# A transformer layer on eight cores: order of the weight loads and of the first key groups in the first stage

## The diff under test

The two loads of the key weights (1152 KB each as stored in bf16) become five, one for each key group, and the weights lie in DRAM and in the buffer group by group. Each of the first three is issued once one of x tiles 0, 1 and 2 has landed, the last two once tile 3 has, the first two pieces of the query weights once tile 6 has, and the other ten once tile 7 has. In the order of work, tiles 4 to 7 no longer come ahead of block 0's key groups: key groups 0 and 1, tile 4, group 2, tile 5, group 3, tile 6, group 4, tile 7, and then block 1's key groups.

```diff
-    seq = [("T", n, 0) for n in range(8)] + kv(0) + kv(1)
+    seq = [("T", n, 0) for n in range(4)] + mixed(kv(0), 4, (1, 2, 3, 4)) + kv(1)
...
-        sWa = sem("sWa")
+        sWk = [sem(f"sWk{k}") for k in range(KVC + 1)]
...
                 if kind == "kv":
-                    e.wait_ge(sWa, 32)
-                    lhs, pitch, col = wkva_bf, KVOUT, oc * 128
+                    e.wait_ge(sWk[oc], 16)
                     m = 64 if oc == KVC else 128
+                    lhs, pitch, col = wkva_bf, m, oc * DC * 128
...
-            hk = DC * KVOUT // 2
-            for k in range(2):
-                e.dma_start(out=wkva_bf[:, k * hk:(k + 1) * hk], in_=wkva_d.ap()[:, k * hk:(k + 1) * hk]).then_inc(sWa, 16)
+            def key_weights(oc):
+                cols = slice(oc * D, min((oc + 1) * D, DC * KVOUT))
+                e.dma_start(out=wkva_bf[:, cols], in_=wkva_d.ap()[:, cols]).then_inc(sWk[oc], 16)
+
+            for n in range(3):
+                e.wait_ge(sXld[n], 16)
+                key_weights(n)
+            e.wait_ge(sXld[0], 32)
+            key_weights(3)
+            key_weights(4)
+            e.wait_ge(sXld[0], 48)
             for oc in range(QLC):
+                if oc == 2:
+                    e.wait_ge(sXld[1], 48)
                 e.dma_start(out=wqa_bf[:, oc * D:(oc + 1) * D], in_=wqa_d.ap()[oc]).then_inc(sWq[oc], 16)
...
-                                     .transpose(1, 0, 2).reshape(128, -1)),
+                                     .transpose(1, 0, 2)),
...
+    wk = weights["wkva"]
+    weights["wkva"] = np.concatenate([wk[:, :, c:c + 128].reshape(128, -1) for c in range(0, wk.shape[2], 128)], axis=1)
```

## What the kernel has to compute

```python
xn = _layernorm(x)
q_latent = xn @ Wqa                     # 2048 -> 1536
kv_comp = xn @ Wkva                     # 2048 -> 512 + 64
c_kv, k_pe = kv_comp[..., :512], kv_comp[..., 512:]
k_pe = _apply_rope(k_pe, cos, sin)
...
x = x + attn @ Wo
x = x + (_silu(xn2 @ w_gate.T) * (xn2 @ w_up.T)) @ w_down.T
```

## Where the time went without the edit

| | before |
|---|---|
| median of 3 runs | 4439.61 us (4439.27 to 4747.76) |
| profiled execution, its own time | 4438.88 us |
| span of the slowest core (5) in the profile | 4437.3 us, granted clock 0.986 |
| core 4 | 4434.0 us, granted clock 0.986 |
| the other six cores | 4405.5 to 4412.3 us, granted clock 0.992 to 0.993 |
| TensorE (PE) matmul busy, core 5 | 4249.4 us, 96% of the span |
| VectorE (DVE), ScalarE (ACT), GpSimd (POOL) busy | 1815.8, 1072.8, 200.9 us |
| PE busy in 0 to 20, 20 to 40, 40 to 60, 60 to 80, 80 to 100 us | 1.86, 1.86, 5.59, 3.91, 20.00 us |
| busy share of the DMA engines in the same five stretches | 0.86, 1.00, 1.02, 1.00, 0.65 |

### Its profile

The page is one execution under the profiler, slowest core; times in us unless marked ns, Lnnn a source line. Parts: engine busy times, 40 slices in busy tenths (PEclk is TensorE's granted clock), DMA queues, the critical chain, the costliest instruction groups (busy, mean ns, idle before and its releaser), DMA issues.

```text
span 4437.3 us, 60694 instructions; the slowest of 8 cores (4405.5 to 4437.3 us)
## 1 busy us (share of the span) xinstructions
PE 4249.4 (96%) x20816; PEld 1992.3 (45%) x20816; DVE 1815.8 (41%) x3230; ACT 1072.8 (24%) x1362; POOL 200.9 (5%) x339
## 2 busy tenths in 40 slices
PE   3998998999999899999999999999999999999999
PEld 2444334444444344444444444444444444444444
DVE  4225456666666433224224224224234334234233
ACT  2323115888888623000000000000000000000000
POOL 0000110000000000000000000000000000000000
PEclk9999789999999999999999999999999999999999
DMA  8374220000001762643543643646744644634632
GB/s 201 96 143 130 71 76 6 22 21 20 21 20 28 181 231 40 100 78 57 95 76 58 97 74 58 98 73 144 137 90 72 107 88 74 98 67 66 99 64 95
DMA packets 108837, 374.43 MB, mean 84 GB/s; under 512 B 10368, under 2 KB 55552, under 8 KB 81664
## 3 DMA queue, kind: packets, MB, share of 16 engines
q0 software_dynamic: 43488, 227.82, 31.6%
q1 hardware_dynamic: 58144, 136.43, 9.9%
q10 hardware_dynamic: 6912, 6.29, 0.4%
HBM read 545.88 MB, written 52.43 MB: 135 GB/s over the span
## 4 chain that ended last, share of the span: by engine, by line
PE 87%; DVE 5%; DMA 3%; issue 2%; ACT 2%; SPq 0%; DVEq 0%; ACTq 0%; POOL 0%; POOLq 0%
PE psW L618 20%; PE psW L623 20%; PE bank L638 15%; PE psW L424 6%; PE psW L594 5%; PE stg L638 5%; PE psW L465 4%; PE psW L518 3%; PE bank L535 3%; PE stg L496 2%; DMA xring<-x 2%; ACT pring L976 2%; PE bank L545 1%; DMA attn_sc<-astage 1%; DVE kodd L754 1%
## 5 line engine op out<-in xcount | busy, mean ns | idle before, releaser
L618 PE MATMUL psW<-xn,wgu 128*128 128x512 bf16 x4096 | 927.8, 380 | 1.4 <-ACT xn L1004 1.4
L623 PE MATMUL psW<-xn,wgu 128*128 128x512 bf16 x4096 | 925.8, 379 | 0.0
L867 DVE TENSOR_TENSOR gated<-silu,psW 128x512 bf16<-128x512 f32 x256 | 176.0, 687 | 1583.2 <-PE psW L623 1583.2
L1036 ACT ACTIVATE silu<-psW 128x512 f32<-128x512 f32 x256 | 152.9, 597 | 2464.1 <-PE psW L618 2464.1
L638 PE MATMUL bank<-wd_bf,gated 128*128 128x512 bf16 x3072 | 704.8, 379 | 0.0
L976 ACT ACTIVATE pring<-psW,bnd 128x1024 bf16<-128x1024 f32 (+3 forms) x640 | 610.1, 983 | 162.4 <-PE psW L518 113.6
L618 PEld LDWEIGHTS psW<-xn,wgu 128*128 128x128 bf16 x4096 | 401.3, 98 | 486.1 <-issue 4.4
L623 PEld LDWEIGHTS psW<-xn,wgu 128*128 128x128 bf16 x4096 | 400.7, 98 | 483.4
L891 DVE TENSOR_TENSOR x<-bank,x 128x512 f32<-128x512 f32 x744 | 512.8, 691 | 129.3 <-DVE x L891 93.6
L638 PEld LDWEIGHTS bank<-wd_bf,gated 128*128 128x128 bf16 x3072 | 300.6, 98 | 362.5
L535 PE MATMUL bank<-pring,vbuf 128*128 128x512 bf16 (+3 forms) x1280 | 341.5, 349 | 7.0 <-DVE astage L807 7.0
(11 more groups left out here) (112 smaller groups left out, 2476.6 us busy)
## 6 DMA issues: line engine op xcount, KB each, us to landing
wgu<-wgu POOLq DMA_DIRECT2D x128, 1024.0 KB, 32.6
wd_bf<-wdT POOLq DMA_DIRECT2D x128, 512.0 KB, 12.1
xring<-x SPq DMA_DIRECT2D x32, 1024.0 KB, 10.0
x<-x SPq DMA_DIRECT2D x16, 1024.0 KB, 10.2
y<-x SPq DMA_DIRECT2D x16, 1024.0 KB, 8.8
attn_sc<-astage SPq DMA_DIRECT2D x64, 128.0 KB, 1.8
wo_bf<-wo POOLq DMA_DIRECT2D x16, 512.0 KB, 31.1
x_sc<-x SPq DMA_DIRECT2D x8, 1024.0 KB, 5.1
```

Of the source, the lines that this page charges most:

```text
L618: mm = e.matmul(psW[:, s * 512:(s + 1) * 512], wgu[k % 8][:, dcx * 128:(dcx + 1) * 128], xn2[:, dcx * TH + s * 512: dcx * TH + (s + 1) * 512],
L623: mm = e.matmul(psW[:, (2 + s) * 512:(3 + s) * 512], wgu[k % 8][:, D + dcx * 128: D + (dcx + 1) * 128], xn2[:, dcx * TH + s * 512: dcx * T ...
```

## Forecast, written ahead of the run

The first stage was taken to wait for x tiles behind queued weights, then TensorE to limit from 43 us. Block 0's key groups, 30 us, less 2 for slow matmuls, gave 4439.6 - 28 = 4411 us, range 4386 to 4427.

## Measured

Change in run time: -0.81%.

| | before | with the change |
|---|---|---|
| median, all 13 executions of each | 4440.12 us | 4393.78 us |
| ratio with its 95% interval | | 0.9919 [0.9893, 0.9945] |
| profiled execution | 4438.88 us | 4393.78 us |
| span of core 5, the slowest | 4437.3 us, granted clock 0.986 | 4392.2 us, granted clock 0.990 |
| the other cores | 4405.5 to 4412.3 us, core 4 4434.0 us | 4374.2 to 4390.1 us |

The kernel is 0.8% faster, and that headline mixes two things. Executions in which a whole die ran at a lower clock are left out of the ratio; of the seven of the kernel before that remain, three took 4413.2 to 4414.9 us and four 4438.2 to 4440.1 us, and the profiled one (4438.9 us) is like the latter. The seven with the change took 4389.7 to 4393.8 us, median 4391.6. Against the three that leaves 23 us (4414.7 less 4391.6); against the four it is 48.

A forecast was written before the change was run, and what follows sets the result against it.

The forecast's parts named there:

- the reason why the first stage waits: First 81 us: all loads start together, about 89 us of transfers are queued, and the x tiles pay for it.
- the room left for the granted clock: Range 4386 to 4427 us: cores 4 and 5 ended 27 us behind; a first-stage shift may soften or deepen that.
- The tiles' schedule: First stage: tiles land at about 7, 10, 13 us; tile 0's copies at 20, 6.3 us a tile, tile 3's 39 to 43.
- An x tile's transfer: First 81 us: a 1 MB x tile takes some 3.3 us of all engines' time.
- The price of a key group: TensorE from 43 us: five key groups at 16 x 379 ns, 6.1 us each; block 0's groups 30 us.
- The four tiles' transposes: TensorE from 43 us: four tiles' transposes at 2.1 us; with the five key groups 39 us, ending at about 82.
- such slow starts: TensorE: slow first matmuls after pauses take 2 us off the gain.
- block 0's key groups done by the time tile 7 is: At about 82 us, where before block 0's key groups, 30 us, were still to come; their time is the gain.
- The base: Whole kernel: the 4439.6 us from which the forecast gain of 28 us was subtracted.
- The way to slower, a relay of groups and tiles: Tile 3 no earlier than 57 us, groups (6.1) and tiles (6.3) alternate: block 1 at 119 us, 4447 us; slower by over 2%: 0.01.
- The query weights: Some 40 us of transfers begun at about 40 us, there well before the first query group at 113.

## Looking back

### Why the prediction was right, and where it was not

The forecast was 4411 us, 28 us less than the 4439.6 measured, with a range of 4386 to 4427. Measured were 4393.8 us. The direction was right, and so was the reason why the first stage waits. The sum was not: what a key group costs was put too high by three quarters, a new wait and a slow start of TensorE were not foreseen, and the time that everything was subtracted from held 25 us that have nothing to do with the first stage. That a gain of 28 us was forecast where the comparisons show 23 is partly luck, since the errors in it cancel for the most part; and the time fell into the range by the room left for the granted clock.

**The main cause.** The forecast named it. The first x tiles shared the DMA engines with all the weights, and TensorE waited for them. With the new loads alone and the old order of work the kernel took 4393.7 us against 4415.8 for the kernel before on the same chip: 22 us, where the whole change gives 23.5 (4392.6 against 4416.1). Of these 22, 14.4 come with mere waits in front of the old loads (4401.7 against 4416.1); the other 8 are the difference from there to the new loads, whose smaller pieces leave tile 3 at 28.0 us instead of 32.6; whether the bytes in flight or the order of the pieces do that was not isolated.

**The tiles' schedule: right at its end, not in its parts.** Forecast were landings at about 7, 10 and 13 us, tile 0's copies at 20 and from there 6.3 us a tile, which puts tile 3's copies at 39 to 43. Tiles 0 to 2 landed by 8.5, 12.1 and 15.9 us (the last two are the moments at which the weight loads that wait for them were issued), tile 0's copies started at 21.1, and tile 3's at 41.3 (56.5 before). But the 6.3 us were read from tiles that did wait 1.2 to 1.3 us for x; where VectorE didn't wait, a tile took 5.0 us (31.37, 36.32, 41.27). What filled the rest was a wait that the forecast had at nothing: tile 3, asked for at 15.9 us beside the first pieces of weights, landed only at 27.6, and VectorE stood still for 5.2 us. A tile of before, with the wait for x that its 6.3 us contain:

```profile
52.78 2.47 DVE L655 BATCH_NORM_STATS2 bnb<-xring 128x6 f32<-128x512 f32 x4 [1.30 <-DMA xring<-x]
```

An x tile's transfer was read as some 3.3 us of all engines' time; by the row that it was read from (31.1% of 220 us for 20.79 MB) it is 3.5 us. Nothing else hangs on it.

**The price of a key group: wrong.** The prediction took 16 x 379 ns = 6.1 us for a group, so 30 us for block 0's five, and called those 30 us the gain. 379 ns is how long one matmul lasts from start to end; they overlap. The row that it was read from has 167.4 us of busy time for 768 matmuls, which is 218 ns apiece, and the five groups that started at 81.48 us took 18.74 us even with a slow beginning. A group costs 3.5 us. The four tiles' transposes were priced too high as well, at 2.1 us each, which is what they took with pauses between them; in the stream of key groups one tile's took 0.9 us (51.30 to 52.19). The Trainium skill, "TensorE: Matmul & The Clock Gate" (section "Wait — 56ns, not 53.3ns?"), gives 215.7 ns from start to start for 512 columns at the full clock, and the 218 here agree.

**What took the place of that error.** With groups of 3.5 us TensorE was through with block 0 and tile 7 at 65.6 us, not at 82. Block 0's groups are 18.7 of what that gains and the earlier tiles the rest: 65.6 is 16 us ahead of the 81.5 at which the groups began before. Had block 1 followed at once, it would have started 34.6 us earlier than the 100.2 us of before. Two things took part of those 34.6 us back. First a new wait: 9.1 us for tile 7's copies, which on VectorE stood behind the statistics of a late tile 9 and the rotation of the keys. Block 1's groups started at 74.75 us, 25.5 us earlier than before. With ten of the query weight pieces held back until tile 9 was there, tile 9 landed in 5.6 us instead of 11.9, the wait fell to 5.6 us and the kernel took 4388.7 us; with each of tiles 4 to 7 one key group earlier the wait fell to 2.5 us and it took 4383.6. Second the clock: after the pause TensorE was granted 0.50 for 5.3 us, and block 1's groups took 2.8 us longer (20.2 for 17.4). The forecast had put 2 us for such slow starts. 25.5 less 2.8 is 22.7 us, the difference of the first query group's start (117.6 to 94.9), and the time, 23 us less, follows it. The forecast had 30 us where 34.6 were there to be won, since its oversized terms made the stage with the change too long, and nothing for the wait of 9.1. The two errors met, and only so did its 28 us come near 23.

**The new order of work.** The forecast counted the whole gain as block 0's key groups done by the time tile 7 is, and that is what the new order is for. Alone it gave 7.6 us (4408.2 against 4415.8). On top of the loads it gave 1 to 2 us, which the noise can't tell from nothing: 4392.6 for the whole change, 4393.7 for the loads alone, each beside its own kernel before. The loads alone, with all key groups behind tile 7, have nearly all of the gain, because tile 7 itself is done 21 us sooner (its transposes start at 58.6 instead of 79.8 us). What the turns win on top the new wait takes back: with each of tiles 4 to 7 one key group earlier the gain was 32.2 us.

**The base and the granted clock.** The prediction subtracted from 4439.6 us, and allowed for a shift of the clock in its range. That is where most of its distance from the measured time lies. On cores 4 and 5 of the profiled execution of before, the step that expands the queries had a granted clock of 0.81 from 500 to 560 us; on core 5 it took 217 us, on core 7 of the same execution 191. From 4414.7 us, the median of the executions near 4414, less 28, the forecast would have been 4387, some 5 us below the measured 4391.6. What brought that fall about stays open: it was in four of the seven executions of before in the table of the result if their 4438 to 4440 us are read so (only the profiled one shows its cores), and in none of 16 later ones on two chips, all of them with 0.992 to 0.994 on every core. That the change removes it is not shown.

**The way to slower, a relay of groups and tiles,** did not come: tile 3's copies were 15 us earlier, and from the first key group to tile 7's transposes TensorE had no gap.

**The query weights** were in time, as forecast: TensorE did not wait for them, though the first query group came at 94.9 us and not at 113.

### What to carry to other kernels

Where a stage begins by waiting for its data, let the weights start behind the tiles that the first work needs, with as few bytes as possible in flight beside a tile that is waited for: that gave 22 us here, and a new order of work on top 1 to 2. It was not done to the end: tile 3 still took 11.7 us beside the first pieces (15.9 to 27.6 us), and tile 9 11.8 beside the ten query pieces. When work is put into the gaps of a chain that several engines run in the same order, look at what each of the others has ahead of the step that is waited for: the rotation and the statistics in front of one copy cost 9 us, and moving the turns by one group brought that wait down to 2.5 us and the time down by 9. Price a row of matmuls by busy time over count, and measure a change against executions whose cores were all granted the same clock.

### What was not expected of the hardware

- After 9.1 us without a matmul the granted clock was 0.50 (1.2 GHz) for 5.3 us, and the first 13 matmuls stood 0.43 us apart. The cost varies from core to core more than with the pause: block 1's groups took 18.9 to 20.4 us after pauses of 8.8 to 10.2 us, 18.8 to 20.4 after 5.6, and after 2.5 to 3.9 us 17.5 on three cores and 19.1 to 20.0 on three others, against 17.4 without a pause. At the first key group of the kernel before, which came right behind transposes, only some 2.5 us were that slow, while the record says 1.00 for 81 to 84 us; there the spacing of the matmuls tells more than the record.
- Two cores of a die, 4 and 5, were granted 0.81 from 500 to 560 us, while the other two had 1.00 in the same stretch of the same work.
- A 1 MB x tile landed in 5.6 us with few weights in flight and in 11.9 us beside ten queued weight pieces of 512 KB.
